# Other order of the routing tail, and a final layer norm shared between VectorE and ScalarE

## The edit

Three places. In the hand-over from the graph layer to the expert steps, ScalarE copies the last turned pair ahead of the exponential of the pair before, the gate's results of consecutive pairs lie in two PSUM banks, TensorE ranks the last pair ahead of the two counting products, and VectorE places the last pair ahead of the tails and tile counts. In the same place the loads and blank tails are dealt out anew: tails 8, 9, 12 and 13 (SyncE) and 10, 11, 14 and 15 (ScalarE) go into the first steps, SyncE reads the first step's registers ahead of its waits, and the weights of steps 1 to 3 are issued at other points. In the final layer norm VectorE no longer subtracts the mean and multiplies by gamma out of PSUM window by window. ScalarE applies scale and shift out of PSUM, VectorE multiplies a whole group by gamma and adds G in one instruction each, and the work of a group is spread over two turns of the loop.

```diff
@@ gate_at
-            return row_bank[0][0:r, (2 * (i % 2) + m) * X:(2 * (i % 2) + m + n) * X]
+            return row_bank[i % 2][0:r, m * X:(m + n) * X]
@@ SyncE
-            for e in (0, 1, 4, 5, 8, 9):
+            for e in (0, 1, 4, 5):
                 blank_tail(sp, e)
...
             sp.wait_ge(steps_ready, 1)
+            first_step = slot_and_expert(0)
             sp.wait_ge(spare_blank, 16)
...
-                if s == 3:
-                    for e in (12, 13):
+                if s in (4, 6):
+                    for e in (2 * s, 2 * s + 1):
                         blank_tail(sp, e)
...
+                at, e = slot_and_expert(s) if s else first_step
...
+                if s == 1:
+                    load_w1(sp, s, e)
@@ ScalarE, hand-over
             for i in range(PAIRS + 2):
+                if i == PAIRS:
+                    tok_keep_turned(i - 1)
                 if i >= 2:
                     tok_raise(i - 2)
...
-                if 1 <= i <= PAIRS:
+                if 1 <= i < PAIRS:
                     tok_keep_turned(i - 1)
...
             act.wait_ge(steps_ready, 1)
-            for s in range(2):
-                load_w1(act, s, expert_of(act, s))
-            for e in (10, 11):
-                blank_tail(act, e)
+            load_w1(act, 0, expert_of(act, 0))
             keep_xs(0)
             act.wait_ge(xs_in[1], 16)
-            for s in range(2, 4):
-                load_w1(act, s, expert_of(act, s))
+            load_w1(act, 2, expert_of(act, 2))
             keep_h(0)
+            load_w1(act, 3, expert_of(act, 3))
             keep_xs(1)
-            for e in (14, 15):
-                blank_tail(act, e)
...
+                if s in (0, 1):
+                    for e in (10 + 4 * s, 11 + 4 * s):
+                        blank_tail(act, e)
@@ ScalarE, final layer norm
+                act.wait_ge(mix_scaled, g + 1)
+                for m in range(n):
+                    last = act.activation(z_t[g % 2][0:r, m, :], mix_at(g, m, r), ACT.Identity, scale=small_[0:r, 4, m:m + 1],
+                                          bias=small_[0:r, 5, m:m + 1])
+                last.then_inc(mix_used, 1)
+                if g > 0:
+                    mix_store(g - 1)
@@ VectorE, hand-over
+            tok_place(PAIRS - 1)
             dve.wait_ge(counted, 2)
...
             tiles_of(tiles_T[:, :], row_bank[1][0:X, 0:P]).then_inc(tiles_ready, 1)
-            tok_place(PAIRS - 1)
@@ VectorE, final layer norm
-                for m in range(n):
-                    last = dve.scalar_tensor_tensor(out=z_t[g % 2][0:r, m, :], in0=mix_at(g, m, r), scalar=mv[0:r, m, 0:1],
-                                                    in1=gamma_sb[0:r, :], op0=ALU.subtract, op1=ALU.mult)
...
-                for m in range(n):
-                    last = dve.scalar_tensor_tensor(out=o_t[u][0:r, m, :], in0=z_t[g % 2][0:r, m, :], scalar=small_[0:r, 4, m:m + 1],
-                                                    in1=G[0:r, i + m, :], op0=ALU.mult, op1=ALU.add)
+            def mix_scale(g):
...
+                dve.wait_ge(sd_known, g + 1)
+                dve.reciprocal(tok_small[g % 2][0:r, 2, 0:n], tok_small[g % 2][0:r, 1, 0:n])
+                refine(tok_small[g % 2], r, 0, n)
+                shift(tok_small[g % 2], tok_mv[g % 2], r, 0, n).then_inc(mix_scaled, 1)
+
+            def mix_times(g):
...
+                dve.wait_ge(mix_used, g + 1)
                 wait(dve, stored[u], 16 * (g // FR))
+                dve.tensor_tensor(o_t[u][0:r, 0:n, :], z_t[g % 2][0:r, 0:n, :], over(gamma_sb[0:r, :], 0, [[0, n], [1, D]]), ALU.mult)
+
+            def mix_add(g):
...
+                dve.tensor_tensor(o_t[u][0:r, 0:n, :], o_t[u][0:r, 0:n, :], G[0:r, i:i + n, :], ALU.add).then_inc(out_ready, 1)
+
+            for g in range(len(FGS)):
+                mix_measure(g)
+                if g > 0:
+                    mix_times(g - 1)
+                mix_scale(g)
+                if g > 0:
+                    mix_add(g - 1)
+            mix_times(len(FGS) - 1)
+            mix_add(len(FGS) - 1)
@@ TensorE, hand-over
+            rank(PAIRS - 1)
             pe.wait_ge(counted, 1)
             pe.matmul(row_bank[1][0:1, 3 * P:3 * P + X], ones[:, 0:1], routed[PAIRS % 2][:, 0, :], start=True, stop=True)
             pe.matmul(row_bank[1][0:X, 0:P], routed[PAIRS % 2][:, 0, :], ones[:], start=True, stop=True).then_inc(counted, 1)
-            rank(PAIRS - 1)
```

More of the change, by code:

```diff
@@ L444, in build @@
         sd_known = sem("sd_known")
+        mix_scaled = sem("mix_scaled")
         mix_used = sem("mix_used")
@@ L604, in _, with slot_and_expert @@
             sp.wait_ge(tails_known, 1)
-            for e in (0, 1, 4, 5, 8, 9):
+            for e in (0, 1, 4, 5):
                 blank_tail(sp, e)
+            def slot_and_expert(s):
+                return sp.value_load(step_row[0:1, s:s + 1], min_val=0, max_val=NSLOT - P), expert_of(sp, s)
             sp.wait_ge(steps_ready, 1)
+            first_step = slot_and_expert(0)
             sp.wait_ge(spare_blank, 16)
@@ L613, in _ @@
                     sp.wait_ge(tails_blank[s // TG], 16 * TG)
-                if s == 3:
-                    for e in (12, 13):
+                if s in (4, 6):
+                    for e in (2 * s, 2 * s + 1):
                         blank_tail(sp, e)
-                at = sp.value_load(step_row[0:1, s:s + 1], min_val=0, max_val=NSLOT - P)
-                e = expert_of(sp, s)
+                at, e = slot_and_expert(s) if s else first_step
                 x8 = s % XR
@@ L851, in _, with mix_store @@
                     keep_xs(s + 2)
-            for g, (i, n) in enumerate(FGS):
+                if s in (0, 1):
+                    for e in (10 + 4 * s, 11 + 4 * s):
+                        blank_tail(act, e)
+            def mix_store(g):
+                i, n = FGS[g]
                 r = LASTR if i == W - 1 else P
-                act.wait_ge(var_known, g + 1)
-                act.activation(tok_small[g % 2][0:r, 1, 0:n], tok_small[g % 2][0:r, 0, 0:n], ACT.Sqrt).then_inc(sd_known, 1)
                 act.wait_ge(out_ready, g + 1)
@@ L862, in _ @@
                     act.dma_start(rows_of(out, i, n), o_t[g % FR][:, 0:n, :]).then_inc(stored[g % FR], 16)
+            for g, (i, n) in enumerate(FGS):
+                r = LASTR if i == W - 1 else P
+                small_ = tok_small[g % 2]
+                act.wait_ge(var_known, g + 1)
+                act.activation(small_[0:r, 1, 0:n], small_[0:r, 0, 0:n], ACT.Sqrt).then_inc(sd_known, 1)
+                act.wait_ge(mix_scaled, g + 1)
[5 more added lines that the diff above has]
+                    mix_store(g - 1)
+            mix_store(len(FGS) - 1)
         @block.vector
@@ L1218, in _, with mix_measure @@
                     add_bias(s // 8, beta_sb[:, :])
[L1221 to L1224, removed]
+            def mix_measure(g):
+                i, n = FGS[g]
+                r = LASTR if i == W - 1 else P
+                mv = tok_mv[g % 2]
                 dve.drain()
@@ L1232, in _ @@
                 dve.drain()
[L1233 to L1240, removed]
@@ L1252, in _ @@
-                dve.drain()
-                wait(dve, stored[u], 16 * (g // FR))
-                for m in range(n):
-                    last = dve.scalar_tensor_tensor(out=o_t[u][0:r, m, :], in0=z_t[g % 2][0:r, m, :], scalar=small_[0:r, 4, m:m + 1],
-                                                    in1=G[0:r, i + m, :], op0=ALU.mult, op1=ALU.add)
-                last.then_inc(out_ready, 1)
+                wait(dve, mix_used, g - 1)
+                dve.tensor_scalar(tok_small[g % 2][0:r, 0, 0:n], mv[0:r, 0:n, 1], EPS, None, ALU.add).then_inc(var_known, 1)
@@ new lines, in mix_scale @@
+            def mix_scale(g):
+                i, n = FGS[g]
+                r = LASTR if i == W - 1 else P
+                dve.wait_ge(sd_known, g + 1)
[3 more added lines that the diff above has]
+            def mix_times(g):
+                i, n = FGS[g]
+                u, r = g % FR, (LASTR if i == W - 1 else P)
+                dve.wait_ge(mix_used, g + 1)
+                wait(dve, stored[u], 16 * (g // FR))
+                dve.tensor_tensor(o_t[u][0:r, 0:n, :], z_t[g % 2][0:r, 0:n, :], over(gamma_sb[0:r, :], 0, [[0, n], [1, D]]), ALU.mult)
@@ new lines, in mix_add @@
+            def mix_add(g):
+                i, n = FGS[g]
+                u, r = g % FR, (LASTR if i == W - 1 else P)
+                dve.drain()
+                dve.tensor_tensor(o_t[u][0:r, 0:n, :], o_t[u][0:r, 0:n, :], G[0:r, i:i + n, :], ALU.add).then_inc(out_ready, 1)
[6 more added lines that the diff above has]
+                    mix_add(g - 1)
```

## The computation

```python
def _L0_ffn_ref(x, gate_w, gate_b, w1, b1, w2, b2, gamma, beta):
    topk_vals, topk_idx = jax.lax.top_k(x @ gate_w + gate_b, 2)
    topk_w = jax.nn.softmax(topk_vals, axis=-1)
    h = jax.nn.relu(jnp.einsum('bsh,ehf->bsef', x, w1) + b1)
    expert_out = jnp.einsum('bsef,efh->bseh', h, w2) + b2
    sel = jnp.take_along_axis(expert_out, topk_idx[:, :, :, None], axis=2)
    y = x + jnp.sum(topk_w[..., None] * sel, axis=2)
    mu, var = jnp.mean(y, -1, keepdims=True), jnp.var(y, -1, keepdims=True)
    return (y - mu) / jnp.sqrt(var + 1e-5) * gamma + beta

x = x + gnn(layernorm(x), src, dst, edge_weight, gnn_W, gnn_bias)
x = x + ffn(layernorm(x)[None], ...)[0]
```

## Baseline

| | |
|---|---|
| median of 3 runs | 3020.85 us |
| the profiled execution's own time | 3014.82 us |
| its span in the profile | 3013.0 us |
| busy PE / VectorE / ScalarE / GpSimd | 2750.1 / 1290.1 / 370.6 / 1761.7 us |
| mean granted TensorE clock | 0.964 |
| from the last block of the graph layer to the first up projection | 2455.9 to 2489.0 us |
| expert steps | 2489.0 to 2916.6 us |
| read-back and final layer norm | 2916.6 to 3013.0 us |

### One profiled run, no edit

One profiled execution on the slowest core, in us unless ns is written; L12 is line 12 of the kernel. 1 busy time (PEld: TensorE's weight loads), 2 busy tenths in 40 slices (PEclk: granted clock), 3 DMA queues, 4 the chain that ended last, 5 costly groups with the idle time before them and its releaser, 6 DMA issues.

```text
span 3013.0 us, 36134 instructions
## 1 busy us (share of the span) xinstructions
PE 2750.1 (91%) x11084; PEld 1927.2 (64%) x11084; DVE 1290.1 (43%) x3136; ACT 370.6 (12%) x977; POOL 1761.7 (58%) x1835
## 2 busy tenths in 40 slices
PE   2899678788999999999999999999999979999986
PEld 1477555556655665566555554544688868999974
DVE  6567533454445544343444333300243333333338
ACT  2510000000000000000000000000253323333320
POOL 5777777777777777777777777772032232332220
PEclk9999888899999999999999999999999989999997
DMA  9688646646566565656555653223665538888765
GB/s 290 147 289 294 221 156 197 199 156 200 169 203 202 177 213 171 208 173 192 182 165 179 193 183 87 87 65 93 200 201 171 167 125 252 249 247 247 248 214 180
DMA packets 486444, 571.86 MB, mean 190 GB/s; under 512 B 92407, under 2 KB 391037, under 8 KB 485966
## 3 DMA queue, kind: packets, MB, share of 16 engines
q1 hardware_dynamic: 232770, 366.54, 38.6%
q10 hardware_dynamic: 191388, 174.34, 17.9%
q0 software_dynamic: 62096, 28.66, 3.8%
HBM read 372.95 MB, written 200.56 MB: 190 GB/s over the span
## 4 chain that ended last, share of the span: by engine, by line
PE 88%; issue 4%; DVE 4%; DMA 1%; DVEq 1%; ACTq 1%; SPq 0%; ACT 0%; POOL 0%; POOLq 0%
PE row L1314 35%; PE row L1317 18%; PE col L1327 9%; PE col L1340 9%; PE row L1420 7%; PE col L1429 6%; PE row L1277 2%; PE eq L1411 1%; PE row L1369 1%; ACTq L713 1%; DMA adj<-zeros 1%; DVE room L1255 0%; DVEq L1247 0%; DVE room L1054 0%; DVE stats L1228 0%
## 5 line engine op out<-in xcount | busy, mean ns | idle before, releaser
L678 POOL DMA_INDIRECT adj<-tot_all,idx_all x1612 | 1544.3, 958 | 512.3 <-issue 491.2
L1314 PE MATMUL row<-room 128*128 128x512 f32 x2352 | 1051.5, 608 | 109.4 <-issue 108.8
L1314 PEld LDWEIGHTS row<-room 128*128 128x128 f32 x2352 | 457.7, 196 | 678.2 <-issue 676.2
L1317 PE MATMUL row<-room 128*128 128x256 f32 x2450 | 539.9, 381 | 4.8 <-DMA room<-adj 4.8
L1317 PEld LDWEIGHTS row<-room 128*128 128x128 f32 x2450 | 467.6, 191 | 90.2 <-issue 28.6
L1054 DVE TENSOR_TENSOR room<-row,room 128x256 f32<-128x256 f32 x49 | 20.8, 425 | 964.0 <-PE row L1317 964.0
L694 POOL DMA_INDIRECT moe_out<-room x113 | 120.5, 1067 | 317.7 <-DVE room L1213 313.6
L688 POOL DMA_INDIRECT slot_in<-room,pos_t x98 | 95.4, 974 | 325.4 <-DVE pos_t L1152 303.2
L1340 PE MATMUL col<-room 128*128 128x256 f32 x1254 | 282.2, 382 | 0.7 <-DVE room L1054 0.7
L1327 PE MATMUL col<-room 128*128 128x256 f32 x1196 | 266.8, 381 | 15.8 <-DVE room L1054 15.8
L1064 DVE TENSOR_TENSOR G<-col,G 128x512 f32<-128x512 f32 x234 | 161.6, 691 | 269.6 <-PE col L1340 136.4
(11 more groups left out here) (180 smaller groups left out, 1625.6 us busy)
## 6 DMA issues: line engine op xcount, KB each, us to landing
room<-adj SPq DMA_DIRECT2D x422, 448.0 KB, 4.5
adj<-zeros ACTq DMA_DIRECT2D x45, 3136.0 KB, 13.6
room<-in_L_ffn_w SPq DMA_DIRECT2D x109, 512.0 KB, 4.4
adj<-tot_all,idx_all POOLq DMA_INDIRECT x1612
room<-adj SPq DMA_DIRECT2D x159, 128.0 KB, 3.3
room<-adj SPq DMA_DIRECT2D x45, 384.0 KB, 3.6
room<-slot_in SPq DMA_DIRECT2D x113, 129.0 KB, 3.6
room<-in_L_ffn_b SPq DMA_DIRECT2D x113, 128.0 KB, 4.2
```

The lines of the kernel that those rows point to most:

```text
L678: pool.indirect_dma_start(adj[:, :], bass.IndirectOffsetOnAxis(ap=idx_all[:, col:col + 1], axis=0), tot_all[:, col:col + 1], None).then_in ...
L1314: last = pe.matmul(row_bank[w % 2][:, :].rearrange("p (h d) -> p h d", h=2), block_, yz(s), start=(s == 0), stop=(s == W - 1))
L1317: last = pe.matmul(row_bank[w % 2][:, D:2 * D], block_, yz(s)[:, 1, :], start=(s == 0), stop=(s == W - 1))
```

## Expected

VectorE was taken to bound the final layer norm, TensorE the unchanged graph layer and expert steps. 3020.85 less 5.5 (final layer norm) less 3.5 (hand-over) gave about 3012 us, between 3005 and 3019.

## On the chip

New time over old: 0.9971, so close to no change.

The changed kernel takes 3008.76 us (median of 10 runs, 3006.27 to 3013.9); the kernel before, in as many runs beside it, 3018.54 us (3015.59 to 3021.58). The ratio is 0.9971, 95% interval 0.9961 to 0.998: between 6 and 12 us faster. The forecast was 3012 us, 3005 to 3019.

A forecast was written before the change was run, and what follows sets the result against it.

The forecast's parts named there:

- VectorE sets the pace of the final part: Final layer norm: VectorE busy 8.4 of every 9.1 us; group period falls from 9.12 to about 8.05 us.
- Six such groups, so 5.5 us: Final layer norm: 1.07 us less per group, 6.4 us over six groups, 5.5 us with a longer last drain.
- ScalarE's part hides behind VectorE: Final layer norm: ScalarE's share, about 3 us per group, is hidden by VectorE's work.
- comes free later: Final layer norm: PSUM is released later, though ScalarE's share hides; no separate size given.
- The copy of the last transposes moves up by 1.9 us, the placing gives another microsecond, both carried by GpSimd's scatter: Hand-over: last copy about 1.9 us sooner, last pair placed before tile counts about 1 us more, both passing through the scatter.
- They carry on to the first slot load's arrival: Hand-over: the gains of copy and placing carry through GpSimd's scatter to the first slot load.
- The early register reads save most of 1.28 us: Hand-over: SyncE reading registers ahead of its wait saves most of 1.28 us.
- Half a microsecond lost to the weight load at the second step: Expert steps: a weight load now delays the second step; half a microsecond off 4 us leaves 3.5 us.
- The way to slower: TensorE's lower clock, sums awaiting PSUM: groups take 9.75 us; weight loads stall first steps 4 us; near 3028 us; slower 0.04.

The follow-up runs named there:

- the new order alone: Kernel before with ScalarE's last copy first, gate in two banks, last pair ranked and placed before the counts; loads, tails, register reads, layer norm old: 3019.89 us, ratio 0.9989.
- the two halves of the hand-over: Kernel before with only the reordered copy, gate banks, ranking and placing (ratio 0.9989), and with only redealt loads, tails and early register reads (0.9996).

## Review

### Why the time came out as forecast, and which steps did not

The forecast was 9 us, 5.5 from the final layer norm and 3.5 from the hand-over between the graph layer and the expert steps. The kernel became 9.8 us faster by its medians (3018.54 to 3008.76 us, ratio 0.9971, interval 0.9961 to 0.998; the 3020.85 us that the forecast started from is the median of three runs and 2.3 us higher). The main cause is two shortenings in separate places: each group of six windows takes VectorE 7.85 us in place of 9.12 in the final layer norm, and the first slot load is issued 24.75 us after the graph layer's last addition in place of 29.9. With the new final layer norm alone the ratio is 0.9985 (0.9976 to 0.9994), with the hand-over and its loads alone 0.9984 (0.9975 to 0.9993), and the two together make the whole within these intervals. The runs can't tell the split, as each interval holds 3 us as well as 5.5; the traced stretches put 3.1 us in the final part and 4.4 us up to it, 7.5 us together. So the total came out near the forecast with some luck: one term was too large, and the runs gave 2 us more than the stretches that the change touches.

*VectorE sets the pace of the final part.* Right but for the waits told below. Two passes over a whole group of 1536 columns were priced at 1.74 us each from a bias addition; they take 1.76 us. The group period was forecast at 8.05 us and is 7.85 us where nothing disturbs it, against 9.12 us before.

*Six such groups, so 5.5 us.* This term was too large: the final part fell from 94.2 us to 91.1 us in the two profiles compared; it lies at 90.1 to 92.6 us in the three profiles with the new layer norm and at 94.2 to 95.3 us in the four with the old one. The step that failed is the sentence that ScalarE's part hides behind VectorE while PSUM merely "comes free later". TensorE idled 3.5 us until ScalarE freed PSUM ahead of the first large group, then ran 6 us at a granted clock of 0.50 (1.2 GHz), and VectorE waited 4.8 us there and 1.8 us two groups on. The kernel before had a smaller form of this: 2.9 us of idle time behind the read-back, slow sums, and 1.9 us of waiting. Against it the first statistic of this group comes 2.0 us later, 0.7 us by the later start of the sums and 1.3 us by more of them at the lower clock. From that statistic to the end the changed kernel takes 60.7 us in place of 65.7; 5.1 us gained less 2.0 us lost is the 3.1 us. With TensorE kept busy ahead of these two groups by products that nobody reads, the clock stayed at 1.00, the waits fell to 1.8 us and nothing, and the final part took 86.4 us. The Trainium skill, "TensorE: Matmul & The Clock Gate", section "What's actually happening", says that the gate's default is throttled and activity releases it; the trace agrees, 0.50 after the idle time and 1.00 after the products.

*The copy of the last transposes moves up by 1.9 us, the placing gives another microsecond, both carried by GpSimd's scatter.* Right: the copy came 2.3 us sooner (2.0 us with the new order alone) and the last scatter started 3.3 us sooner.

*They carry on to the first slot load's arrival.* Right for the changed kernel, but for a reason that the forecast did not see. With the new order alone the slot load was issued 3.6 us sooner and then took 5.07 us to arrive, in a stretch with the DMA engines busy 1.01 of the time, so the first up projection gained 0.5 us. With the weight loads and blank tails dealt out later, and that load issued no sooner, it arrived in 2.17 us. The redealing, which the forecast counted only as a cost of half a microsecond, is what let the order pay.

*The early register reads save most of 1.28 us.* Right: with them put back, the first slot load is issued 1.4 us after the scatter has landed, against 0.2 us in the three profiles with early reads.

*Half a microsecond lost to the weight load at the second step.* About right in size: from the first to the second up projection the changed kernel takes 5.82 us, the kernel before 5.49 us, and ScalarE now issues a weight load between its relu and the copy that this projection waits for. Another 0.67 us, unforeseen, is lost at the seventh step, whose up projection waits for its weights. In all the stretch to the last expert result fell by 4.4 us (460.2 to 455.8) where 3.5 were forecast, but 1.4 us of it can't be put down to the change: the third step took 3.83 us in place of 5.24, with TensorE's granted clock at 1.00 in place of 0.72, and other profiles show either time with the old hand-over and with the new. Over all profiles with order and loads changed the stretch fell by 2.5 to 4.9 us.

*The way to slower.* Its mechanism, sums at the lower clock behind a late release of PSUM, was real, but it struck some groups and not all: of the six groups' periods one came to 9.55 us, two to 8.2 us and two to 7.85 us (the first, with only a small group's passes in it, to 5.2), as the clock came back within each group that it struck.

What stays open: whether the two halves of the hand-over make exactly the whole, since single profiles of the same hand-over differ by about 1 us; where the other 2 us between the 9.8 us of the medians and the 7.5 us of the stretches lie, if they are not scatter (the interval is 6 to 12 us); and how much of the wait ahead of the first large group would go if ScalarE freed PSUM sooner, which was not tried, though the read-back let these sums start only 0.7 us sooner before.

### What to carry to other kernels

Moving work from the engine that sets the pace to an idle one lengthens the loop through the buffers between them; price the wait of the engine that fills those buffers, and the clock that TensorE has after that wait, before the saving is counted. When a small load on the critical path is made to start sooner, look at what the DMA engines carry at the new time: here loads and blank tails that were not needed yet cost it 3 us until they were put behind it. Where a part of the program that the change doesn't touch scatters by as much as the gain, measure stretches from a fixed point in the trace rather than spans.

### What the runs showed of the hardware

A load of 129 KB arrived 2.17 us after its issue with the DMA engines about a third busy (0.31), and after 5.07 us behind 1 MB of weights and among blank tails (1.01). Pairs of TensorE's products started 0.85 us apart at a granted clock of 0.50 and 0.43 us apart at 0.99, on either side of a change of clock inside one group; 24 matrix instructions whose results nobody read (5.5 us of TensorE in two places) were worth 4 to 6 us of the final part. Six passes over 256 columns (scale and add) took VectorE 2.46 us where one addition over 1536 took 1.76 us. The graph layer ended anywhere within 8 us from one profile to the next.
